# 52 more products with zeros on TensorE, at 18 places of a hand-written order

## The chip, the cores and the metric

The program runs on the 8 cores of one Trainium2 chip. Each core works on one of eight batch elements, and no core waits for another. The metric is the device time in microseconds of the slowest core; the time before is the median of three runs, 412.85 us.

## The reference

Four transformer layers follow one another on x (8, 256, 256), with a conditioning vector (8, 256) and a context (8, 77, 192). Each has self-attention, cross-attention over the context and a feed-forward part, each on a layer norm that the conditioning vector scales and shifts. All have 16 heads; layers 0 and 1 have heads of 64, layers 2 and 3 heads of 16. Layer 0 turns queries and keys by a rotary table. One of the layers, cut:

```python
def _L3_xcond_ref(x, context, time_emb, ...):
    mod = jax.nn.silu(time_emb) @ Wmod + bmod
    sh1, sc1, sh2, sc2, sh3, sc3 = jnp.split(mod, 6, axis=-1)
    h = _ln(x, ln1_w, ln1_b) * (1 + sc1[:, None, :]) + sh1[:, None, :]
    qkv = h @ Wqkv + bqkv
    q, k, v = jnp.split(qkv, 3, axis=-1)
    x = x + _attn(q, k, v) @ Wos + bos
    h = _ln(x, ln2_w, ln2_b) * (1 + sc2[:, None, :]) + sh2[:, None, :]
    x = x + _attn(h @ Wq + bq, context @ Wk + bk, context @ Wv + bv) @ Woc + boc
    h = _ln(x, ln3_w, ln3_b) * (1 + sc3[:, None, :]) + sh3[:, None, :]
    x = x + jax.nn.gelu(h @ W1 + b1, approximate=False) @ W2 + b2
```

## The kernel before

A core keeps its 256 tokens in two tiles of 128 ("tok" 0 and 1) and goes through twelve stages, lettered a to l: self, cross and ff of layer 0 are a, b, c, those of layer 1 d, e, f, and so on. Weights arrive as f32 chunks of 128x1024, and ScalarE and GpSimd (or VectorE) split them into a high and a low f16 part. Activations are split in the same way, so one product is three f16 matmuls (lines 584 to 586: high by high, high by low, low by high). Matmuls write into eight banks of PSUM; banks 6 and 7 gather the output projection of tok 0 and tok 1.

Each engine works through an order written out as text, and semaphores alone keep them together. In PE_TEXT a token names an operation, its stage, an index, the tok and the banks it writes. H turns the normalised x (line 672); q, k, v, K, V, f, g, u are projections; x, y, z are rotary products (line 745); S makes scores (lines 786, 803); T transposes probabilities (line 817); W weighs the values; R turns the heads (line 861); O adds two parts of the output projection. So Ta204 is T of stage a, unit 2, tok 0, into bank 4. The answer to a T or S is taken by ScalarE and VectorE, in orders of their own.

A token that begins with Z computes nothing: Z613 is 13 matmuls of a 128x128 block of zeros with 128x512 zeros into bank 6. For banks 6 and 7 it waits until ScalarE has copied the sum of the stage before out of them (x_copied); for banks 0 to 5 until the bank's last content has been taken. The helper is keep_clock:

```python
def keep_clock(b, n, outs):
    if b < OUT_BANK:
        pe.wait_ge(bank_taken[b], outs)
    elif outs:
        wait_sum_read(b - OUT_BANK, STAGES[outs - 1])
    for _ in range(n):
        nc.tensor.matmul(banks[b][:], zeros[:, 0:P], zeros[:], start=True, stop=True)
```

The order before holds 210 such matmuls, and eight more run ahead of it.

Of the kernel before, what the change touches and what calls it, by code (L numbers as in the profile page):

```python
# [97 lines left out]


PE_TEXT = """  # L100
Z606 qa000 ka001 ka012 xa003 ya004 qa105 ya010 ka101 xa102 ka113 qa015 Sa0041 ya100 ya112 qa113 va011 Sa2045 xa113
Z602 va111 xa014 va000 Ta003 Ta102 Ta204 Z601 va100 Ta305 Sa4032 Wa004 Z603 Ra000 Ta404 Wa103 Sa0151 Oa00 Ra100
Ta503 Sa6024 Oa10 Ta010 Ta115 Nb001 Wa203 Sa2115 Ra202 Ta603 Wa010 Ta704 Oa20 Ta212 Sa4110 Ta315 Z704 Ra014 Z703
Sa6102 Wa301 Kb103 Ta415 Ta514 Ra301 Oa01 Wa110 Ta614 Oa30 Ta712 Wa211 Ra110 Kb005 Ra211 Vb104 Wa312 Oa11 Hb0050
zb103 Ra312 Z601 Oa21 zb001 Oa31 qb004 qb102 Vb000 xb005 Hb0131 Z601 xb104 Z606 Sb002 Sb105 Z603 qb010 qb114 Sb301
Tb003 xb012 Tb105 Sb200 Tb304 xb111 Wb102 Wb005 Sb013 Tb201 Rb100 Sb112 Rb005 Wb304 Z601 Sb211 Wb202 Rb304 Tb010
Tb113 Rb202 Ob00 Tb215 Sb314 Wb111 Ob10 Wb013 Wb210 Ob20 Rb015 Ob30 Rb112 Rb213 Tb314 Z703 Ob01 Wb310 Hc0015 Z401
Ob11 Ob21 Rb314 fc003 Ob31 fc102 Ke100 Ke001 Ve005 Oc00 Hc0143 Oc10 Oc20 Ve102 Oc30 fc011 fc113 Z702 Hd0045 Oc01
Oc11 Oc21 kd102 Oc31 vd101 qd103 kd004 Hd0150 vd002 qd001 kd014 qd010 vd015 Sd0032 Sd2014 kd110 Z602 qd115 Td003
vd111 Td100 Td205 Sd4023 Z601 Wd001 Td300 Sd6045 Rd001 Z601 Td402 Wd100 Td501 Od00 Rd103 Sd0104 Td602 Td705 Z702  # L110
Wd201 Od10 Sd4135 Z701 Td014 Td110 Rd201 Wd302 Z703 Ch005 Sd2121 Rd300 Td413 Td514 Od20 Od30 Sd6105 Wd014 Td212
Td311 Z701 Wd213 Vh005 Rd014 Td610 Td713 Rd212 Wd111 Od01 Wd314 Rd110 Kh003 He0012 Rd314 Od11 Od21 Od31 qe100 qe004
He0112 Se200 Z602 Se004 Z601 qe011 Te202 Te000 qe114 Se011 Se112 We000 Z601 Se314 Te011 Se210 Re002 Z604 We011 Te112
Se104 Re011 Oe00 We200 Te312 We111 Te214 Te100 Re111 Oe01 Se302 We214 We100 We311 Oe11 Re214 Re312 Te301 Re100 Oe21
Re204 Oe31 We302 Oe10 Oe20 Z102 Re301 Hf0104 Z504 Oe30 Z701 gf115 uf112 Hf0010 uf014 gf015 gf000 uf001 gf102 uf105
Of01 Of11 Of21 Of00 Of31 Of10 Of20 Of30 Z001 Hg0104 Z213 Hg0021 kg015 qg010 vg014 kg001 vg002 qg005 Z604 Sg0101
Sg4124 Z613 Tg013 Tg115 Sg2110 Tg412 Z601 Tg513 Sg6145 Wg010 Tg212 Tg311 Sg2003 Wg214 Tg611 Tg715 Sg0040 Wg112 Tg201
Tg303 Wg315 Tg004 Sg6025 Rg013 Wg101 Tg100 Sg4042 Og01 Tg601 Tg703 Wg005 Tg404 Z601 Tg500 Z601 Hh0152 Z605 Wg201
Wg304 qh010 Rg003 Z602 Sh0125 Sh2114 Og00 Z701 Th010 Z705 Th113 Th212 Hh0015 Th314 Z702 Wh113 Wh212 Wh314 qh001
Wh015 Z703 Rh010 Z701 Sh2042 Sh0035 Z704 Oh01 Th201 Th300 Kk004 Th002 Vk003 Wh201 Wh300 Th105 Z601 Wh001 Hi0120  # L120
Wh105 Z604 Rh003 fi015 Oh00 fi111 Z705 Hi0002 Oi01 Oi11 Oi21 fi003 Oi31 fi105 Z602 Oi00 Hj0110 Oi10 Z202 Oi20 Oi30
kj012 vj013 qj015 Z704 Hj0001 Z709 kj002 qj005 vj003 Z603 Sj2101 Sj4025 Z610 Tj214 Tj313 Sj0001 Z603 Tj404 Tj505
Sj4123 Wj110 Tj004 Tj101 Sj2002 Wj205 Tj411 Tj513 Sj6052 Wj004 Tj201 Tj300 Z601 Sj6145 Wj213 Tj601 Tj702 Sj0135
Wj100 Tj612 Tj714 Wj301 Tj013 Rj000 Tj111 Z604 Oj00 Wj015 Wj312 Z703 Rj013 Hk0001 Z704 Oj01 qk004 Z604 Sk2052 Sk0030
Hk0114 Z604 Tk205 Z603 qk011 Wk204 Tk305 Tk002 Z601 Sk0143 Wk301 Z601 Tk105 Wk000 Sk2121 Tk014 Z601 Wk100 Tk115
Rk003 Tk210 Wk012 Z601 Wk114 Ok00 Tk315 Wk213 Z705 Wk312 Z701 Hl0041 Rk010 Z604 Ok01 fl005 fl103 Hl0120 Z610 Ol00
fl011 Ol10 fl114 Ol20 Ol01 Ol30 Ol11 Ol21 Ol31
"""

ACT_TEXT = """  # L130
# [1605 lines left out]
```

## Time and profile before

| what | value |
|---|---|
| median of three runs | 412.85 us (411.52 to 418.11) |
| the profiled execution, its own time | 411.26 us |
| its span on the slowest core (core 4) | 409.3 us |
| spans of the eight cores | 405.6 to 409.3 us |
| TensorE, VectorE, ScalarE, GpSimd busy | 362.5, 317.4, 294.4, 170.4 us |

The span goes from a core's first instruction to its last; 411.26 - 409.3 = 1.96 us of the time lie around it. "PEclk" is the share of the full 2.4 GHz that TensorE's clock was granted: 0.50 is 1.2 GHz. Busy time of TensorE counts a matmul to its modelled end, which lies behind the start of the next, so a row of matmuls is best read by its starts. Bracketed in a row of the timeline stands the idle time of the engine before it and what ended it.

### The profile page before, as it was taken

The numbers are of one execution on the slowest core, as the hardware profiler recorded it, in microseconds if no ns is written. First come the engines' busy times: TensorE is split into PE (matmuls) and PEld (weight loads), VectorE is DVE, ScalarE is ACT, GpSimd is POOL, SyncE is SP. The second block draws the span as 40 slices with busy tenths as digits, with TensorE's granted clock in tenths as the row PEclk, the third lists the DMA queues.
The fourth block names the chain that finished last, engine by engine and source line by source line (L and its number), as shares of the span: only waits on it lengthen the run. The fifth ranks groups of instructions, "written<-read, shape, count | busy, mean of one in ns | idle before, by whom it ended". The sixth has DMA issues, their size and how long they took to land.

```text
span 409.3 us, 11449 instructions; the slowest of 8 cores (405.6 to 409.3 us)
## 1 busy us (share of the span) xinstructions
PE 362.5 (89%) x4312; PEld 264.4 (65%) x4312; DVE 317.4 (78%) x758; ACT 294.4 (72%) x729; POOL 170.4 (42%) x116
## 2 busy tenths in 40 slices
PE   0999689999989899989998997998888988998997
PEld 0664366766768687668777885466666764665666
DVE  4779998999974668999688666999774558997952
ACT  1567499776997997986575583797793777966853
POOL 2499764797479589762000058200060260000000
PEclk9999899999998999999999998999996999999999
DMA  6984662442836646463000015620030000000000
GB/s 150 294 256 119 172 195 98 123 139 75 287 105 206 198 119 187 141 198 117 2 2 2 3 55 130 156 76 2 2 105 2 2 0 2 2 2 2 2 2 27
DMA packets 11781, 38.42 MB, mean 94 GB/s; under 512 B 1303, under 2 KB 2768, under 8 KB 11728
## 3 DMA queue, kind: packets, MB, share of 16 engines
q1 hardware_dynamic: 11728, 37.69, 30.8%
q8 instruction: 36, 0.59, 0.6%
q14 instruction: 17, 0.14, 0.1%
HBM read 37.42 MB, written 0.26 MB: 92 GB/s over the span
## 4 chain that ended last, share of the span: by engine, by line
PE 41%; DVE 23%; ACT 13%; POOL 9%; issue 6%; DMA 4%; SPq 2%; DVEq 0%; ACTq 0%; POOLq 0%
PE bank L584 9%; PE bank L586 7%; PE bank L585 7%; PE bank L664 5%; DVE turned L1158 5%; PE bank L817 5%; DVE neg_max L1350 5%; POOL ff_w L1545 4%; DMA staging<-in_w 4%; ACT probs L1065 4%; PE bank L786 2%; POOL self_w L1545 2%; PE bank L861 2%; ACT ff_w L933 1%; ACT L1115 1%
## 5 line engine op out<-in xcount | busy, mean ns | idle before, releaser
L1065 ACT ACTIVATE probs<-bank,neg_max 128x256 f32<-128x256 f32 (+1 forms) x256 | 83.3, 413 | 19.1 <-DVE neg_max L1350 18.3
L1567 POOL TENSOR_TENSOR rstd<-var_eps,minus_half 128x1 f32<-128x1 f32 x24 | 13.1, 549 | 150.6 <-DVE var_eps L1170 149.1
L1158 DVE TENSOR_TENSOR turned<-bank,turned 128x512 f16<-128x512 f32 (+1 forms) x96 | 63.8, 681 | 5.6 <-ACT turned L1076 5.1
L664 PE MATMUL bank<-zeros 128*128 128x512 f16 x218 | 62.6, 403 | 0.0
L1350 DVE TENSOR_REDUCE neg_max<-bank 128x2 f32<-128x512 f32 (+1 forms) x96 | 57.0, 612 | 5.7 <-PE bank L803 2.1
L817 PE MATMUL bank<-ident,probs 128*128 128x128 f32 (+1 forms) x384 | 56.3, 280 | 5.3 <-DVE ff_w L1256 3.5
L1076 ACT CAST turned<-bank 128x512 f16<-128x512 f32 (+1 forms) x96 | 54.5, 592 | 5.5 <-PE bank L817 5.0
L817 PEld LDWEIGHTS bank<-ident,probs 128*128 128x128 f32 (+1 forms) x384 | 42.5, 144 | 12.6 <-ACT probs L1065 5.4
L1545 POOL TENSOR_TENSOR cross_w<-staging,cross_w 128x1024 f16<-128x1024 f32 (+1 forms) x21 | 43.8, 2085 | 15.3 <-ACT cross_w L933 13.4
L1545 POOL TENSOR_TENSOR self_w<-staging,self_w 128x1024 f16<-128x1024 f32 x18 | 38.3, 2128 | 28.0 <-ACT self_w L933 27.6
L1545 POOL TENSOR_TENSOR ff_w<-staging,ff_w 128x1024 f16<-128x1024 f32 x18 | 38.3, 2130 | 15.6 <-ACT ff_w L933 14.4
L1158 DVE TENSOR_TENSOR tall<-bank,tall 128x256 f16<-128x256 f32 (+1 forms) x50 | 24.9, 503 | 12.6 <-ACT tall L1054 6.9
L664 PEld LDWEIGHTS bank<-zeros 128*128 128x128 f16 x218 | 21.3, 103 | 19.0 <-issue 8.2
L584 PE MATMUL bank<-hidden,ff_w 128*128 128x128 f16 x160 | 29.7, 229 | 0.0
L585 PE MATMUL bank<-hidden,ff_w 128*128 128x128 f16 x160 | 29.6, 229 | 0.0
L586 PE MATMUL bank<-hidden,ff_w 128*128 128x128 f16 x160 | 29.5, 228 | 0.0
L584 PE MATMUL bank<-hidden,self_w 128*128 128x128 f16 x160 | 27.7, 219 | 1.5 <-DVE hidden L1158 1.3
L584 PEld LDWEIGHTS bank<-values,turned 128*128 128x128 f16 x256 | 21.6, 96 | 9.9 <-issue 8.9
L933 ACT CAST self_w<-staging 128x1024 f16<-128x1024 f32 x20 | 20.9, 1047 | 9.6 <-DMA staging<-in_w 9.2
L585 PE MATMUL bank<-hidden,self_w 128*128 128x128 f16 x160 | 27.7, 219 | 0.0
L586 PE MATMUL bank<-hidden,self_w 128*128 128x128 f16 x160 | 27.7, 219 | 0.0
L1555 POOL TENSOR_TENSOR staging<-staging,cond 128x1024 f32<-128x1024 f32 x10 | 23.5, 2355 | 7.7 <-DMA staging<-in_mod_w 6.5
(203 smaller groups left out, 1118.7 us busy)
## 6 DMA issues: line engine op xcount, KB each, us to landing
staging<-in_w SPq DMA_DIRECT2D x58, 512.0 KB, 5.7
staging<-in_mod_w SPq DMA_DIRECT2D x11, 512.0 KB, 4.3
x<-in_x SPq DMA_DIRECT2D x1, 256.0 KB, 2.7
staging<-in_w SPq DMA_DIRECT2D x1, 256.0 KB, 4.3
out_dram<-x SPq DMA_DIRECT2D x2, 128.0 KB, 1.7
cond<-in_cond SPq DMA_DIRECT2D x1, 128.0 KB, 5.6
cos_t<-in_cos_t SPq DMA_DIRECT2D x1, 128.0 KB, 6.9
sin_t<-in_sin_t SPq DMA_DIRECT2D x1, 128.0 KB, 7.8
```

Source lines behind the costliest of these rows:

```text
L584: nc.tensor.matmul(o, left[HI], right[HI], start=start, stop=False)
L585: nc.tensor.matmul(o, left[HI], right[LO], start=False, stop=False)
L586: return nc.tensor.matmul(o, left[LO], right[HI], start=False, stop=stop)
L664: nc.tensor.matmul(banks[b][:], zeros[:, 0:P], zeros[:], start=True, stop=True)
L817: last = nc.tensor.transpose(bank(name)[0:n, i * P:(i + 1) * P], probs[:, ring, i * n:(i + 1) * n], ident[:])
L933: nc.scalar.copy(chunk_out(c, HI), staged(c)).then_inc(weights_high, 1)
L1065: last = nc.scalar.activation(probs[:, n % PROBS, r * w:(r + 1) * w], bank(name, k)[:, r * w:(r + 1) * w], ACT.Exp, bias=neg_max[:, n % 4, ...
L1076: nc.scalar.copy(turned[0:n, UNITS[name] % TURNED, HI], bank(name)[0:n]).then_inc(turned_high, 1)
L1158: return nc.vector.tensor_tensor(o, src, high, ALU.subtract)
L1350: nc.vector.tensor_reduce(neg_max[:, n % 4, 0:st.per], s, AXX, ALU.max, negate=True).then_inc(max_made, 1)
L1545: nc.gpsimd.tensor_tensor(chunk_out(c, LO), staged(c), chunk_out(c, HI), ALU.subtract)\
L1555: nc.gpsimd.tensor_tensor(s, s, cond[:, 0 if c[1] < 2 else 1].unsqueeze(1).to_broadcast([P, 4, D]), ALU.mult).then_inc(mod_multiplied, 1)
```

## The change

In PE_TEXT 52 more matmuls with zeros are put in, and nothing else: new Z tokens in front of twelve operations, and a higher count in six tokens that were there (Z001 becomes Z010, so nine more). No operation changes its place, its banks or its waits. The places are those ahead of which TensorE idled longest in a measured run. By operation that follows: ka001 +1, Ta204 +13, Wa203 +3, xb005 +1, Wb304 +1, Wb310 +2, Hc0015 +1, kd102 +3, Rd201 +4, qe100 +1, Hg0104 +9, Sg6145 +1, Wh001 +5, Hj0001 +3, Sj2101 +1, Sj4123 +1, Rj013 +1, Sk2052 +1.

The lines of the diff run over because the text is wrapped again; cut to the tokens around each edit:

```diff
-Z606 qa000 ka001
+Z606 qa000 Z601 ka001
...
-Ta003 Ta102 Ta204 Z601 va100
+Ta003 Ta102 Z613 Ta204 Z601 va100
...
-Ta115 Nb001 Wa203
+Ta115 Nb001 Z703 Wa203
...
-Vb000 xb005
+Vb000 Z601 xb005
...
-Rb005 Wb304 Z601
+Rb005 Z601 Wb304 Z601
...
-Z703 Ob01 Wb310 Hc0015 Z401
+Z703 Ob01 Z002 Wb310 Z101 Hc0015 Z401
...
-Oc21 kd102
+Oc21 Z203 kd102
...
-Td110 Rd201
+Td110 Z704 Rd201
...
-Od31 qe100
+Od31 Z601 qe100
...
-Of30 Z001 Hg0104 Z213
+Of30 Z010 Hg0104 Z213
...
-Tg513 Sg6145
+Tg513 Z601 Sg6145
...
-Th105 Z601 Wh001 Hi0120 Wh105 Z604 Rh003
+Th105 Z606 Wh001 Hi0120 Wh105 Z604 Rh003
...
-qj015 Z704 Hj0001 Z709 kj002 qj005 vj003 Z603 Sj2101
+qj015 Z707 Hj0001 Z709 kj002 qj005 vj003 Z604 Sj2101
...
-Tj505 Sj4123
+Tj505 Z601 Sj4123
...
-Wj312 Z703 Rj013 Hk0001 Z704 Oj01 qk004 Z604 Sk2052
+Wj312 Z704 Rj013 Hk0001 Z704 Oj01 qk004 Z605 Sk2052
```

## Rows read from the trace of the kernel before

**Rows 1.** The page: busy time by engine, the granted clock, the zero products.

```profile
PE 362.5 (89%) x4312; PEld 264.4 (65%) x4312; DVE 317.4 (78%) x758; ACT 294.4 (72%) x729; POOL 170.4 (42%) x116
...
PEclk9999899999998999999999998999996999999999
...
L664 PE MATMUL bank<-zeros 128*128 128x512 f16 x218 | 62.6, 403 | 0.0
```

**Rows 2.** The cores: span and mean granted clock of two of them.

```profile
core 0: 407.0 us, clock 0.991
...
core 4: 409.3 us, clock 0.978
```

**Rows 3.** Busy time by stretch, core 4: PE, PEld, DVE, ACT, POOL, PEclk, DMA.

```profile
46.90:50.30 3.40, 3.14 (x10) 1.69 (x11) 3.33 (x10) 2.32 (x5) 1.58 (x3) 0.50 0.97 296
118.60:122.00 3.40, 1.87 (x22) 1.26 (x22) 2.60 (x7) 3.03 (x7) 3.22 (x3) 1.00 0.52 166
122.00:125.40 3.40, 3.40 (x26) 2.98 (x24) 1.04 (x4) 2.90 (x6) 3.04 (x3) 0.50 0.56 178
...
248.30:251.70 3.40, 3.40 (x10) 1.21 (x9) 2.97 (x8) 1.12 (x4) 3.40 (x3) 0.50 0.50 152
...
309.70:316.50 6.80, 6.01 (x44) 4.76 (x44) 2.18 (x10) 2.48 (x9) 0.00 (x0) 0.50 0.01 2
```

**Rows 4.** Timeline of TensorE, core 4: start, time, instruction, idle before and releaser.

```profile
47.16 1.09 PE L817 MATMUL bank<-ident,probs 128*128 128x128 f32 x4 [3.45 <-DVE ff_w L1256]
...
120.66 0.44 PE L672 MATMUL bank<-ident,xn 128*128 128x128 f32 x2 [0.53 <-DVE xn L1176]
...
143.06 0.22 PE L584 MATMUL bank<-hidden,self_w 128*128 128x128 f16 x1 [0.97 <-DVE hidden L1158]
...
178.42 0.41 PE L861 MATMUL bank<-ident,heads 128*128 128x128 f32 x2 [1.33 <-DVE heads L1373]
...
247.78 0.44 PE L672 MATMUL bank<-ident,xn 128*128 128x128 f32 x2 [2.33 <-DVE xn L1176]
...
256.75 1.03 PE L664 MATMUL bank<-zeros 128*128 128x512 f16 x4
...
307.54 0.17 PE L584 MATMUL bank<-values_c,turned 77*128 77x17 f16 x1 [1.53 <-issue]
...
310.64 0.68 PE L861 MATMUL bank<-ident,heads 128*128 128x128 f32 x2 [0.79 <-DVE heads L1373]
...
317.41 1.24 PE L664 MATMUL bank<-zeros 128*128 128x512 f16 x5
318.49 0.43 PE L672 MATMUL bank<-ident,xn 128*128 128x128 f32 x2
```

**Rows 5.** Timeline of TensorE, core 1, at four of the same operations.

```profile
119.79 0.44 PE L672 MATMUL bank<-ident,xn 128*128 128x128 f32 x2 [0.53 <-DVE xn L1176]
...
141.69 0.22 PE L584 MATMUL bank<-hidden,self_w 128*128 128x128 f16 x1 [0.97 <-DVE hidden L1158]
...
246.44 0.44 PE L672 MATMUL bank<-ident,xn 128*128 128x128 f32 x2 [2.34 <-DVE xn L1176]
...
254.55 1.03 PE L664 MATMUL bank<-zeros 128*128 128x512 f16 x4
```

**Rows 6.** Timeline of TensorE, core 0: Rh003 and Hi0002.

```profile
310.13 0.69 PE L861 MATMUL bank<-ident,heads 128*128 128x128 f32 x2
...
316.16 0.44 PE L672 MATMUL bank<-ident,xn 128*128 128x128 f32 x2 [0.26 <-DVE xn L1176]
```

**Rows 7.** Timeline of VectorE, core 4, its stop in the stretch behind Ta204.

```profile
51.51 0.69 DVE L1158 TENSOR_TENSOR values<-bank,values 128x512 f16<-128x512 f32 x1 [0.61 <-ACT values L985]
```

**Rows 8.** Timeline of VectorE, core 0, the same stretch.

```profile
51.82 0.69 DVE L1158 TENSOR_TENSOR values<-bank,values 128x512 f16<-128x512 f32 x1 [0.83 <-ACT values L985]
52.83 0.69 DVE L1350 TENSOR_REDUCE neg_max<-bank 128x2 f32<-128x512 f32 x1 [0.33 <-PE bank L803]
```

**Rows 9.** Busy time by stretch, core 0, columns as in rows 3.

```profile
307.80:311.20 3.40, 3.21 (x24) 1.71 (x25) 1.81 (x9) 1.40 (x5) 0.00 (x0) 0.50 0.00 0
```

More of the change, by code:

```diff
@@ L100 @@
 PE_TEXT = """
[L101 to L125, printed above, removed]
@@ L126 @@
-Rk003 Tk210 Wk012 Z601 Wk114 Ok00 Tk315 Wk213 Z705 Wk312 Z701 Hl0041 Rk010 Z604 Ok01 fl005 fl103 Hl0120 Z610 Ol00
-fl011 Ol10 fl114 Ol20 Ol01 Ol30 Ol11 Ol21 Ol31
+Z606 qa000 Z601 ka001 ka012 xa003 ya004 qa105 ya010 ka101 xa102 ka113 qa015 Sa0041 ya100 ya112 qa113 va011 Sa2045
+xa113 Z602 va111 xa014 va000 Ta003 Ta102 Z613 Ta204 Z601 va100 Ta305 Sa4032 Wa004 Z603 Ra000 Ta404 Wa103 Sa0151 Oa00
+Ra100 Ta503 Sa6024 Oa10 Ta010 Ta115 Nb001 Z703 Wa203 Sa2115 Ra202 Ta603 Wa010 Ta704 Oa20 Ta212 Sa4110 Ta315 Z704
@@ new lines @@
+Ra014 Z703 Sa6102 Wa301 Kb103 Ta415 Ta514 Ra301 Oa01 Wa110 Ta614 Oa30 Ta712 Wa211 Ra110 Kb005 Ra211 Vb104 Wa312 Oa11
+Hb0050 zb103 Ra312 Z601 Oa21 zb001 Oa31 qb004 qb102 Vb000 Z601 xb005 Hb0131 Z601 xb104 Z606 Sb002 Sb105 Z603 qb010
+qb114 Sb301 Tb003 xb012 Tb105 Sb200 Tb304 xb111 Wb102 Wb005 Sb013 Tb201 Rb100 Sb112 Rb005 Z601 Wb304 Z601 Sb211
+Wb202 Rb304 Tb010 Tb113 Rb202 Ob00 Tb215 Sb314 Wb111 Ob10 Wb013 Wb210 Ob20 Rb015 Ob30 Rb112 Rb213 Tb314 Z703 Ob01
+Z002 Wb310 Z101 Hc0015 Z401 Ob11 Ob21 Rb314 fc003 Ob31 fc102 Ke100 Ke001 Ve005 Oc00 Hc0143 Oc10 Oc20 Ve102 Oc30
@@ new lines @@
+fc011 fc113 Z702 Hd0045 Oc01 Oc11 Oc21 Z203 kd102 Oc31 vd101 qd103 kd004 Hd0150 vd002 qd001 kd014 qd010 vd015 Sd0032
+Sd2014 kd110 Z602 qd115 Td003 vd111 Td100 Td205 Sd4023 Z601 Wd001 Td300 Sd6045 Rd001 Z601 Td402 Wd100 Td501 Od00
+Rd103 Sd0104 Td602 Td705 Z702 Wd201 Od10 Sd4135 Z701 Td014 Td110 Z704 Rd201 Wd302 Z703 Ch005 Sd2121 Rd300 Td413
+Td514 Od20 Od30 Sd6105 Wd014 Td212 Td311 Z701 Wd213 Vh005 Rd014 Td610 Td713 Rd212 Wd111 Od01 Wd314 Rd110 Kh003
+He0012 Rd314 Od11 Od21 Od31 Z601 qe100 qe004 He0112 Se200 Z602 Se004 Z601 qe011 Te202 Te000 qe114 Se011 Se112 We000
@@ new lines @@
+Z601 Se314 Te011 Se210 Re002 Z604 We011 Te112 Se104 Re011 Oe00 We200 Te312 We111 Te214 Te100 Re111 Oe01 Se302 We214
+We100 We311 Oe11 Re214 Re312 Te301 Re100 Oe21 Re204 Oe31 We302 Oe10 Oe20 Z102 Re301 Hf0104 Z504 Oe30 Z701 gf115
+uf112 Hf0010 uf014 gf015 gf000 uf001 gf102 uf105 Of01 Of11 Of21 Of00 Of31 Of10 Of20 Of30 Z010 Hg0104 Z213 Hg0021
+kg015 qg010 vg014 kg001 vg002 qg005 Z604 Sg0101 Sg4124 Z613 Tg013 Tg115 Sg2110 Tg412 Z601 Tg513 Z601 Sg6145 Wg010
+Tg212 Tg311 Sg2003 Wg214 Tg611 Tg715 Sg0040 Wg112 Tg201 Tg303 Wg315 Tg004 Sg6025 Rg013 Wg101 Tg100 Sg4042 Og01 Tg601
@@ new lines @@
+Tg703 Wg005 Tg404 Z601 Tg500 Z601 Hh0152 Z605 Wg201 Wg304 qh010 Rg003 Z602 Sh0125 Sh2114 Og00 Z701 Th010 Z705 Th113
+Th212 Hh0015 Th314 Z702 Wh113 Wh212 Wh314 qh001 Wh015 Z703 Rh010 Z701 Sh2042 Sh0035 Z704 Oh01 Th201 Th300 Kk004
+Th002 Vk003 Wh201 Wh300 Th105 Z606 Wh001 Hi0120 Wh105 Z604 Rh003 fi015 Oh00 fi111 Z705 Hi0002 Oi01 Oi11 Oi21 fi003
+Oi31 fi105 Z602 Oi00 Hj0110 Oi10 Z202 Oi20 Oi30 kj012 vj013 qj015 Z707 Hj0001 Z709 kj002 qj005 vj003 Z604 Sj2101
+Sj4025 Z610 Tj214 Tj313 Sj0001 Z603 Tj404 Tj505 Z601 Sj4123 Wj110 Tj004 Tj101 Sj2002 Wj205 Tj411 Tj513 Sj6052 Wj004
@@ L128 @@
+Tj201 Tj300 Z601 Sj6145 Wj213 Tj601 Tj702 Sj0135 Wj100 Tj612 Tj714 Wj301 Tj013 Rj000 Tj111 Z604 Oj00 Wj015 Wj312
+Z704 Rj013 Hk0001 Z704 Oj01 qk004 Z605 Sk2052 Sk0030 Hk0114 Z604 Tk205 Z603 qk011 Wk204 Tk305 Tk002 Z601 Sk0143
+Wk301 Z601 Tk105 Wk000 Sk2121 Tk014 Z601 Wk100 Tk115 Rk003 Tk210 Wk012 Z601 Wk114 Ok00 Tk315 Wk213 Z705 Wk312 Z701
+Hl0041 Rk010 Z604 Ok01 fl005 fl103 Hl0120 Z610 Ol00 fl011 Ol10 fl114 Ol20 Ol01 Ol30 Ol11 Ol21 Ol31
 """
```

## The prediction

> **What bounds the kernel now.** I read the page first: TensorE is busy 89% of the span, VectorE 78%, ScalarE 72%, and the line of the granted clock is at 9 or more in nearly every slice [rows 1]. The reader is to see two things. The 89% hold 62.6 us of products with zeros (218 of them), so TensorE is busier than its useful work asks. And the clock is granted almost always, so that what it can still give back is small. The view of the cores puts a size on that: core 4 ended last, at 409.3 us with a mean clock of 0.978, core 0 at 407.0 with 0.991 [rows 2].
>
> The busy times by stretch then show where core 4 loses its clock: at 0.50 in 46.9 to 50.3, in 122.0 to 125.4, in 248.3 to 251.7, and in 309.7 to 316.5 [rows 3]. TensorE was busy 1.87 of 3.40 us in the stretch ahead of the fall at 122.0. The timeline of TensorE shows what lies ahead of each fall: 3.45 us idle up to 47.16; 0.53 us up to 120.66, the last of several short gaps; 2.33 us up to 247.78; 1.53 us up to 307.54 [rows 4]. Core 1 had the same 0.53 and 2.34 us idle and went on at the pace of the higher clock: its rows are the undisturbed pace of the same operations [rows 5]. So a gap makes a fall possible, and where on the core's time it lies decides.
>
> **The change part by part.** Nothing is removed or moved. 52 products of 512 columns are put in, each in front of an operation that waited. One costs what the rows of zeros at full clock say: five of them start at 317.41 and the operation behind them at 318.49, so (318.49 - 317.41) / 5 = 0.216 us each [rows 4]. All 52 are 11.2 us of TensorE, if nothing hid them.
>
> What hides them is the idle time at each place. The four largest additions: 13 x 0.216 = 2.81 us into 3.45 idle (Ta204), 9 x 0.216 = 1.94 into 2.33 (Hg0104), 5 x 0.216 = 1.08 into 1.53 (Wh001), 4 x 0.216 = 0.86 into 1.33 (Rd201) [rows 4]. Thirteen other places repeat a pattern, one to three zeros into half a us to one us of idle time; two of them stand for it, Hc0015 (0.53 - 0.22 = 0.31 us left at 120.66) and kd102 (0.97 - 0.65 = 0.32 left at 143.06) [rows 4]. The eighteenth place, in front of ka001 near 18 us, has no idle time on core 4. I take 0 for it (the next long wait of TensorE, 3.45 us at 47.16, absorbs it) and 0.2 us, one zero, as its upper bound.
>
> The waits that the zeros bring are not late ones: tokens Z6 and Z7 wait for a copy of the stage before, Z002, Z101, Z203 and Z010 for a bank that the operation behind them wants as well, and whose last user was seven or more operations earlier. If a zero were late, the operation would start right behind it: at 318.49 it did, with no idle, after five zeros that the fall before had made late [rows 4]. So the price of lateness is the overlap alone.
>
> What the operations wait for is named in the rows: ff_w, xn, hidden and heads, all made by VectorE. Filling a gap moves none of them [rows 4]. The gain can come from the clock alone. On core 4, fall by fall:
> - 47: TensorE runs the values' product at half clock, ScalarE gets it late, and VectorE, which works without a break on both sides, stands still for 0.61 us. That is what comes back. On core 0 it is 0.83 + 0.33 = 1.16 us [rows 7, 8].
> - 122: from 120.66 to 143.06 core 4 needs 22.40 us; core 1, without the fall, 141.69 - 119.79 = 21.90. So 0.50 us [rows 4, 5].
> - 248: 256.75 - 247.78 = 8.97 us against 254.55 - 246.44 = 8.11 on core 1. So 0.86 us [rows 4, 5].
> - 310: 318.49 - 310.64 = 7.85 us against 316.16 - 310.13 = 6.03 on core 0, which is 1.82 us [rows 4, 6]. Core 0 had the lower clock itself until 311.2 [rows 9], some 1.1 us of that stretch. Half of it at most, 0.5 us, is lost there, nothing at least; I take 0.3.
>
> Core 4: 0.61 + 0.50 + 0.86 + 1.82 + 0.3 = 4.1 us, from 409.3 to 405.2. Core 0 has only the first and the last: 1.16 + 0.3 = 1.5 us, from 407.0 to 405.5. The other six ended before core 4 and lose to falls of the same kind; I take it that none lands behind core 0. The slowest core is then at 405.5: 3.8 us less span.
>
> A rule of the Trainium skill speaks against most of this. First the row: 2.33 us of idle time ahead of 247.78 were enough for the clock to go to 0.50 at 248.3, and short gaps, with 1.87 us busy of 3.40, were enough at 122.0 [rows 3, 4]. TensorE: Matmul & The Clock Gate, section Why this matters for your kernels, asks only that there be no idle gap of TensorE longer than about 3 us. By that rule only the gap of 3.45 us matters, and core 4 would gain 0.6 us. The trace does not agree; the rule is kept as a rival below.
>
> **The rivals.**
> - Forecast (0.70): on all cores the falls go, with perhaps one left. Span 405.5 us, and with what lies around it, 411.26 - 409.3 = 1.96, a time of 407.5. The fall at 310 is the one I trust least: behind the filled gap come short products and 0.79 us idle up to 310.64, which gets no zeros [rows 4]. If it stays on one slow core, it costs up to 1.8 us. The profiled execution was also the best of those shown (median 412.85, 1.6 us above it). For both together I add 0.8 and forecast 408.3.
> - Only the long gap counts (0.08): the other falls depend on something else, such as the mere count of products. Core 4 gains 0.61 us, the time is 410.7 (times shown: to 412.2). The rule of the Trainium skill named above (TensorE: Matmul & The Clock Gate) would make it so. Against it: the falls behind 2.33 us and less [rows 4].
> - The falls move (0.12): zeros repair these places, and since each core runs through its later stages 1 to 3 us earlier, the clock falls behind other gaps, above all in the small-head stages after 250, where short products run with short gaps and most places get nothing. Three such falls at 0.5 to 0.9 us each on the slowest core take 1.5 to 2.7 us back: 409.0 to 410.2.
> - Slower than before (0.05): a waiting operation is taken up late when zeros have just run in front of it. It decides from 0.21 us a place on (3.8 us over 18 places); one whole zero of 0.216 each is 3.9 us and cancels the gain, two are 7.8 us and give 407.5 + 7.8 = 415.3. Against it: the operation at 318.49 started one slot behind the last zero.
> - More than forecast (0.05): the fall near 47 hides more than VectorE's idle time shows, because half clock for 3.4 us can cost TensorE itself 1.7 us there. Core 0 then gains up to 0.5 us more, and with 0.5 instead of 0.3 for its fall at 308 the time is 407.5 - 0.7 = 406.8.
>
> **How the numbers follow.** The range goes from 406.3 (the last case, and 0.5 us for a faster start than core 0 had) to 412.0 (the falls move, or only the long gap counts, measured in an execution like the median one before). It leaves out the slower case and the worst of the spread, under 2 in 10. A change of 2%, about what a measurement of this kernel can tell from no change, is 8.3 us: 404.6 or 421.1. Core 4's whole loss to the clock, at 0.978 mean, is 2 x 0.022 x 409.3 = 18 us at half clock, at most 9 us of work, and that only if TensorE were the bound throughout. So faster by over 2% needs nearly all of that: 0.04. Slower by over 2% needs 2.5 zeros' worth of delay at each place: 0.03. Within 2%: 0.93.
>
> **What would show it.** Right: in the changed kernel the view of the cores has a mean clock of 0.99 or more on each core; 13 zeros run from about 43.6, the idle time ahead of Ta204 is 0.4 to 0.8 us instead of 3.45, and ahead of Hg0104 about 0.4 instead of 2.33; the 22.40, 8.97 and 7.85 us of core 4 are 21.9, 8.1 and 5.7 to 6.0; VectorE has no stop near 51; the span is 405 to 406. Wrong: an operation with zeros in front that starts later against VectorE's result than now; a clock of 0.50 in a stretch that has it now at 1.00; or the distances above unchanged with the clock at full.

## The result, and the profile after

| | before | after |
|---|---|---|
| median of 12 runs each | 412.69 us | 409.89 us |
| ratio, with its 95% interval | | 0.9957 (0.9938 to 0.9976) |
| the profiled execution's own time | 411.26 us | 410.7 us |
| its span on the slowest core | 409.3 us (core 4) | 408.6 us (core 3) |
| mean of its eight spans | 407.2 us | 405.6 us |

The change made the kernel faster by 0.4%, some 1.8 us; forecast were 408.3 us and a gain of 1.1%. The measured 409.89 lies inside the range of 406.3 to 412.0. (The ratios, and the means over executions below, leave disturbed executions out; they lift the median of before, so the ratio is nearer to 1 than the quotient of the medians.)

The view of the cores of the kernel after answers to [rows 2]:

```profile
core 0: 404.0 us, clock 1.000
core 1: 407.5 us, clock 1.000
core 2: 404.4 us, clock 1.000
core 3: 408.6 us, clock 0.996
core 4: 406.3 us, clock 1.000
core 5: 403.7 us, clock 1.000
core 6: 404.7 us, clock 0.996
core 7: 405.7 us, clock 1.000
```

The clock is at 0.996 or more on all eight, and core 4, which ended last before, gained 3.0 us. Of these 1.1 lie ahead of Ta204, where the start of that operation differs by some 1.5 us between the cores in both kernels. The spans now differ by 4.9 us instead of 3.7, and they do so at the same clock: cores 1 and 5, both at 1.000, end 3.8 us apart, of which 1.4 lie ahead of Ta204 and 2.4 behind it. Something other than the clock now takes part in setting the end.

The page of the kernel after, with the lines of [rows 1]:

```profile
PE 368.3 (90%) x4364; PEld 265.0 (65%) x4364; DVE 316.9 (78%) x758; ACT 294.0 (72%) x729; POOL 170.4 (42%) x116
...
PEclk9999999998999999999999999999999999999999
...
L664 PE MATMUL bank<-zeros 128*128 128x512 f16 x270 | 73.4, 388 | 0.0
```

The 52 zeros are there (270 instead of 218). The timeline of TensorE on core 4, after, at the places of [rows 4]:

```profile
42.80 2.75 PE L664 MATMUL bank<-zeros 128*128 128x512 f16 x12
46.07 0.63 PE L817 MATMUL bank<-ident,probs 128*128 128x128 f32 x4 [0.53 <-DVE ff_w L1256]
...
245.11 2.32 PE L664 MATMUL bank<-zeros 128*128 128x512 f16 x10
...
247.83 0.44 PE L672 MATMUL bank<-ident,xn 128*128 128x128 f32 x2 [0.40 <-DVE xn L1176]
...
309.81 0.44 PE L861 MATMUL bank<-ident,heads 128*128 128x128 f32 x2 [0.79 <-DVE heads L1373]
...
315.51 0.44 PE L672 MATMUL bank<-ident,xn 128*128 128x128 f32 x2 [0.26 <-DVE xn L1176]
```

The gap ahead of Ta204 is 0.53 us instead of 3.45, that ahead of Hg0104 0.40 instead of 2.33, and both operations still wait for the same result of VectorE: no zero is late. The four matmuls of Ta204 take 0.63 us instead of 1.09, those of Rh003 0.44 instead of 0.68: that is the clock. And 315.51 - 309.81 = 5.70 us is the distance from Rh003 to Hi0002 that was 7.85.

To find where the rest went I matched TensorE's matmuls with the order in PE_TEXT, and took the distance between the starts of the same two operations on every core. In us, cores 0 to 7:

```
                           before                                            after
Ta204  to Wa103    7.84 7.84 7.27 7.38 7.25 7.57 7.84 7.84    6.48 on all
zb103  to xb005    7.99 7.78 7.79 7.79 7.78 7.78 7.79 7.79    8.35 8.86 7.79 9.24 9.55 7.81 7.87 8.96
xb005  to Wb304   16.04 on all, to 0.04                      16.04 on all but core 3: 16.91
Hc0015 to Hd0045  17.70 on all but cores 3, 4: 17.97, 17.96  17.70 on all
vd111  to Rd201   17.12 on all but core 0: 17.35             17.12 18.43 17.12 18.60 17.21 17.11 17.12 17.12
Hg0104 to Sg0101   9.37 9.37 10.24 10.23 10.23 10.24 9.37 9.37   9.37 on all
Rh003  to Hi0002   6.03 6.40 7.00 6.47 7.85 6.93 6.36 6.36    5.69 on all but core 6: 7.12
Hi0002 to Ol31    87.30 to 87.38                             87.29 to 87.42
```

Four rows show what the zeros were forecast to do. Two rows, zb103 to xb005 and vd111 to Rd201, are longer in this execution, on five and on two cores, and their excess over 7.80 and 17.13 us adds up to 0.41 us over the eight cores before and to 8.89 us after. Core 3 has the largest sum of the two, 2.9 us, and ended last. Between Ta204 and Ol31, the last operation of the order, the fastest core after needs 354.20 us and core 3 357.90; the difference of 3.7 us is 1.4 + 0.9 + 1.5 us from the second, third and fifth row.

What stands in the second row is told by the chain that ended last, after, core 3 (start, length, what):

```profile
79.48 2.11 POOL ff_w L1545
81.66 5.44 DMA staging<-in_w
87.20 1.05 ACT self_w L933
...
88.69 0.43 ACT keys_c L977
89.15 0.07 DVE keys_c L1158
...
90.15 0.69 DVE ff_w L1243
90.84 0.61 DVE by_sin L1243
91.49 1.54 PE bank L745 x2
```

And by the timelines of ScalarE, VectorE and TensorE on that core:

```profile
87.20 1.05 ACT L933 CAST self_w<-staging 128x1024 f16<-128x1024 f32 x1 [1.70 <-DMA staging<-in_w]
...
89.15 0.97 DVE L1158 TENSOR_TENSOR keys_c<-bank,keys_c 64x308 f16<-64x308 f32 x2 [1.49 <-ACT keys_c L977]
...
91.49 1.54 PE L745 MATMUL bank<-by_sin,rot_m 128*128 128x512 f32 x2 [1.86 <-DVE by_sin L1243]
```

GpSimd is done with a staging slot at 81.59; the load of weight chunk 26, part of the self-attention weights of stage d, starts at 81.66 and lands 5.44 us later. ScalarE has the cast of that chunk in its queue ahead of the second half of stage b's keys, and stands in front of it for 1.70 us. The weights themselves are not wanted yet, but the keys behind them are: VectorE stands for 1.49 us, and TensorE for 1.86 us in front of xb005. On core 3 the clock then fell as well (0.54 in the stretch behind):

```profile
88.40:91.80 3.40, 1.54 (x7) 0.73 (x6) 2.61 (x5) 2.33 (x4) 3.22 (x3) 1.00 0.01 2
91.80:95.20 3.40, 3.40 (x7) 1.37 (x6) 3.40 (x6) 1.33 (x3) 2.19 (x2) 0.54 0.00 0
```

The fifth row has the same cause with chunk 50, timeline of ScalarE, core 3:

```profile
165.02 0.86 ACT L1065 ACTIVATE probs<-bank,neg_max 128x256 f32<-128x256 f32 x2
167.79 1.05 ACT L933 CAST self_w<-staging 128x1024 f16<-128x1024 f32 x1 [1.91 <-DMA staging<-in_w]
```

How the load differs is seen by the eight cores. Issue and landing of chunk 26, from the trace's records of the DMA queue and its semaphore (us):

```
core                    0     1     2     3     4     5     6     7
before  issued       83.1  81.8  81.6  82.3  82.7  81.6  81.6  83.3
        to landing    4.2   3.6   3.5   3.5   3.5   3.5   3.5   3.8
after   issued       80.4  82.0  81.1  81.7  80.9  80.5  80.1  81.3
        to landing    4.5   5.1   3.5   5.4   5.7   3.6   3.7   5.2
```

Seven of eight cores issue it earlier, by 0.5 to 2.7 us, but on cores 1, 3, 4 and 7 it takes 1.3 to 2.3 us longer. Busy times by stretch of core 3, after (last three columns: clock, busy share of the DMA engines, GB/s):

```profile
82.00:83.00 1.00, 1.00 (x8) 0.68 (x7) 0.97 (x5) 0.60 (x1) 1.00 (x1) 1.00 0.00 0
83.00:84.00 1.00, 0.99 (x10) 0.58 (x8) 1.00 (x3) 1.00 (x4) 1.00 (x1) 1.00 0.38 45
84.00:85.00 1.00, 1.00 (x9) 0.74 (x7) 1.00 (x5) 0.75 (x4) 1.00 (x2) 1.00 0.88 205
85.00:86.00 1.00, 1.00 (x18) 0.97 (x16) 0.89 (x4) 0.49 (x2) 1.00 (x1) 1.00 0.85 213
86.00:87.00 1.00, 1.00 (x21) 1.00 (x19) 0.93 (x4) 0.00 (x0) 0.20 (x1) 1.00 0.98 385
```

And of core 5, after, where the same load is through in 3.6 us:

```profile
81.00:82.00 1.00, 1.00 (x8) 0.58 (x5) 0.97 (x4) 0.50 (x1) 1.00 (x1) 1.00 0.68 86
82.00:83.00 1.00, 0.99 (x9) 0.68 (x8) 0.89 (x3) 1.00 (x3) 1.00 (x2) 1.00 0.84 303
83.00:84.00 1.00, 1.00 (x8) 0.70 (x8) 1.00 (x5) 0.81 (x4) 1.00 (x1) 1.00 1.00 406
```

The load of core 3 begins later behind its issue, and then runs for two microseconds at 205 and 213 GB/s, where core 5 had 303 and 406. That the loads of the eight cores hinder one another would fit these rows, but it is not shown: each core's times count from its own start, and no run here separates the causes of a slow load.

### The profile page after: what moved, and what is told of

Same layout as the page of the kernel before. It is cut to its first block, busy times and chain, and to the rows that moved or that the text cites. A ratio compares the mean times of both kernels' runs of the same rounds, so it can differ in the third digit from the quotient of the medians.

```text
span 408.6 us, 11553 instructions; the slowest of 8 cores (403.7 to 408.6 us)
## 1 busy us (share of the span) xinstructions
PE 368.3 (90%) x4364; PEld 265.0 (65%) x4364; DVE 316.9 (78%) x758; ACT 294.0 (72%) x729; POOL 170.4 (42%) x116
## 4 chain that ended last, share of the span: by engine, by line
PE 39%; DVE 23%; ACT 13%; POOL 12%; issue 6%; DMA 5%; SPq 2%; ACTq 0%; DVEq 0%; POOLq 0%
PE bank L584 8%; PE bank L586 6%; PE bank L585 6%; DMA staging<-in_w 5%; DVE turned L1158 5%; PE bank L817 5%; POOL ff_w L1545 5%; DVE neg_max L1350 4%; PE bank L664 4%; ACT probs L1065 4%; POOL self_w L1545 3%; PE bank L786 3%; POOL cross_w L1545 2%; PE bank L861 2%; ACT ff_w L933 1%
## 5 line engine op out<-in xcount | busy, mean ns | idle before, releaser
L664 PE MATMUL bank<-zeros 128*128 128x512 f16 x270 | 73.4, 388 | 0.0
L664 PEld LDWEIGHTS bank<-zeros 128*128 128x128 f16 x270 | 25.9, 100 | 22.0 <-issue 5.7
L584 PE MATMUL bank<-hidden,ff_w 128*128 128x128 f16 x160 | 27.4, 219 | 0.0
L586 PE MATMUL bank<-hidden,ff_w 128*128 128x128 f16 x160 | 27.4, 219 | 0.0
L585 PE MATMUL bank<-hidden,ff_w 128*128 128x128 f16 x160 | 27.4, 219 | 0.0
```

Source lines behind the costliest of these rows:

```text
L584: nc.tensor.matmul(o, left[HI], right[HI], start=start, stop=False)
L585: nc.tensor.matmul(o, left[HI], right[LO], start=False, stop=False)
L586: return nc.tensor.matmul(o, left[LO], right[HI], start=False, stop=stop)
```

## The experiments

The expectations weigh mainly two readings of the missing gain. W: a weight chunk that lands no earlier takes the gain back where ScalarE's or GpSimd's queue stands in front of it. Its rivals: falls of the clock that stay or move decide, or the zeros themselves delay something (Z). Below, "waits" are the excess defined above, summed over eight cores of the profiled execution. Each ratio is against executions of the kernel before on the same chip, measured beside it; so ratios of different experiments also differ by that sample, and where two variants are compared with each other their own medians are given.

**One part alone, and all but that part.** The 13 zeros ahead of Ta204, which fill the longest gap:

```diff
-Ta003 Ta102 Ta204 Z601 va100
+Ta003 Ta102 Z613 Ta204 Z601 va100
```

> The kernel before plus the 13 zeros in front of Ta204 and nothing else. Theory W (weight chunks): the fall near 47 us goes and the stretch from Ta204 to Wa103 shrinks from 7.25 to 7.84 us to about 6.5, but the cores then come earlier to the weight chunk that ScalarE waits for near 86 us, and Hb0131/xb005 comes late instead: the stretch from zb103 to xb005 grows from 7.8 to 8.3 us or more on several cores. Ratio to before 0.998 to 1.000. Theory Z (the zeros in front of an operation delay it): there is no zero in front of xb005 here, so that stretch stays 7.8 and the whole 0.8 to 1.2 us arrives: ratio 0.997 to 0.998.

Ratio 1.0012 (0.9988 to 1.0035): no gain, though the distance from Ta204 to Wa103 is 6.48 us on all cores. The waits were 6.01 us. Two cores also have a fall near 380 us, where no core had one before (88.3 us from Hi0002 to Ol31 instead of 87.3), and three have one near 122. ScalarE on the slowest core of this run, core 4:

```profile
88.75 1.04 ACT L932 CAST self_w<-staging 128x1024 f16<-128x1024 f32 x1 [0.91 <-DMA staging<-in_w]
```

The other way round, the changed kernel without these 13:

> The changed kernel without the 13 zeros in front of Ta204 (39 of the 52 stay). Theory W: the fall near 47 us is back, the wait for the chunk near 86 us is small on most cores (the stretch from zb103 to xb005 7.8 to 8.0), and nearly all of the gain stays: ratio 0.996 to 0.998. Theory Z: the stretch from zb103 to xb005 still shows 8.3 us or more, as its zero is there, and with 0.8 to 1.2 us less gained the ratio is 0.998 to 1.000.

Ratio 0.9986 (0.9964 to 1.0008), and the waits were there too, 6.10 us, with the clock falling again between 45 and 49 us. By W this kernel should have kept most of the gain and had few waits. That is a miss: the waits do not need the 13 zeros, and both numbers are what Z expected. It pointed to the waits as something that changes from execution to execution; the last executions below bear on that.

**The late places alone.** Z001 becomes Z010 ahead of Hg0104, and Z601 becomes Z606 ahead of Wh001: 14 zeros, both behind the places of the two waits.

> The kernel before plus only the 9 zeros in front of Hg0104 and the 5 in front of Wh001 (14 of the 52). The falls near 248 and 306 us go. Theory W: they are worth 0.86 and 0.3 to 1.8 us on the cores that had them, behind the last weight chunk that anything waits for, so they carry most of the measured gain: ratio 0.995 to 0.997. Theory Z: no zero delays an operation before 245 us, so the kernel is faster than the changed one: ratio 0.993 or lower.

Ratio 0.9955 (0.9928 to 0.9982), by its ratio as much as the 52; by the medians, 410.66 against 409.89 us, somewhat less. Waits 3.62 us, though nothing is changed in this kernel ahead of 245 us: this much the unchanged order can have too. Hg0104 to Sg0101 9.37 us on all cores; Rh003 to Hi0002 5.87 in the mean, as with all 52.

**Do the zeros next to the waits cause them?** The changed kernel without Z601 ahead of xb005 and Z704 ahead of Rd201:

> The changed kernel without the one zero in front of xb005 and without the four in front of Rd201. Theory W: nothing changes but for idle time that is no longer filled: the stretch from zb103 to xb005 is still above 8.3 us on several cores, ratio 0.995 to 0.997, as the changed kernel. Theory Z: both stretches return to 7.8 and 17.1 us and the slowest core gains over 1 us on the changed kernel: ratio 0.992 to 0.994.

Waits 9.50 us, up to 9.65 us from zb103 to xb005 and 20.26 from vd111 to Rd201 on one core: with no zero next to them they are as large. So these zeros do not cause them, and Z falls for these two places. The ratio, 0.9938 (0.9908 to 0.9969), lies where Z expected it, but the median, 410.09 us, is that of the changed kernel (409.89): nothing was gained by leaving the zeros out.

**Take the waits away.** From the sixth chunk on only half of each is loaded, and in the place of the missing half stands what an earlier chunk left there (so the output is not the reference's); every instruction of the compute engines stays.

```diff
-sp.dma_start(staged(c), src).then_inc(chunk_in[slot_of(c)], 16)
+dst = staged(c)
+if n >= SLOTS:
+    half = chunk_columns(c) // 2
+    dst, src = dst[:, 0:half], src[:, 0:half]
+sp.dma_start(dst, src).then_inc(chunk_in[slot_of(c)], 16)
```

In the order of before, and in that of after:

> The kernel before, but each weight and modulation chunk after the first five is loaded to its first half of the columns alone (half the bytes; the other half of the slot keeps old values, so the output is not the reference's). It takes the waits for chunks away and leaves all engine work. Theory W (chunk waits set the slowest core): the waits near 90 us (zb103 to xb005 over 7.8) and near 170 us (vd111 to Rd201 over 17.1) vanish on all cores, and the kernel is faster by 0.5 to 2 us. Theory P (those waits are small in the kernel before, and the measured gain is small because the falls cost less than the timelines say): time within 0.5 us of the kernel before.

> The changed kernel with the same half-size chunk loads as the light kernel before (the output is not the reference's for the same reason). Theory W: with no chunk to wait for, the removed falls arrive in full: this is 3 to 4 us faster than the light kernel before, 0.985 to 0.990 of the kernel before. Theory P: the distance between the two light kernels is the same 1.8 us as between the kernels themselves.

Ratios 0.9925 (0.9896 to 0.9955) and 0.9871 (0.9841 to 0.9901). In both, zb103 to xb005 is 7.8 us and vd111 to Rd201 17.12 on every core, while a stretch without waits keeps its length (xb005 to Wb304 16.04). A third stretch shortens with them: Wa103 to zb103, 28.80 and 28.60 us in the mean with full loads, is 28.20 to 28.23 on every core in both. Two things follow. Late chunks cost the kernel before some 3 us on its slowest core (412.65 against 409.88), more than the 0.5 to 2 expected, and they cost the kernel after about as much (409.89 against 407.47). And with no such waits the 52 zeros are worth 409.88 - 407.47 = 2.4 us, not the 3 to 4 expected.

The same light loads with one part of the zeros each:

> The light kernel before (chunk loads of half size, so the output is not the reference's) plus the 13 zeros in front of Ta204 alone. Theory W: without chunk waits the 1.1 us that the fall near 47 us costs a core on average arrive: ratio 0.989 to 0.991, against 0.9925 of the light kernel before. Rival (the gain at 47 us is lost to something other than the chunks, as it was in the full kernel): 0.992 to 0.993.

> The light kernel before plus only the 9 zeros in front of Hg0104 and the 5 in front of Wh001 (the output is not the reference's). It prices the two late falls with no chunk wait in play: Rh003 to Hi0002 5.69 us on six or more cores, Hg0104 to Sg0101 9.37 on all; ratio 0.990 to 0.992. If the late falls carry the whole gain as in the full kernel, it is as fast as the light changed kernel, 0.987 to 0.988.

The 13 zeros: 0.9922 (0.9895 to 0.9950), no different from the 0.9925 without them, where W expected 0.989 to 0.991: a second miss of W. The 14 late ones: 0.9903 (0.9877 to 0.9928). So even without late chunks the time of the slowest core doesn't show the 1.1 us that every core gains at Ta204; the mean from Ta204 to Ol31 went from 355.51 to 355.03 only, since in this execution the falls at 122, 248 and 307 cost 0.2 us more each in the mean (the last two 9.57 and 6.57 us instead of 9.37 and 6.35; at 122 five cores had one instead of two), and the slowest cores were among those that had them. Whether the 13 zeros bring such falls about or chance does is not shown by one execution each. The late zeros take these falls away and draw the cores together: 354.5 to 355.2 us.

**The fall that stays.** In the profile after, core 6 has its clock at 0.50 from 306.9:

```profile
303.50:306.90 3.40, 2.17 (x31) 1.26 (x32) 2.54 (x12) 1.15 (x5) 0.00 (x0) 1.00 0.00 0
306.90:310.30 3.40, 3.40 (x28) 2.73 (x28) 0.64 (x3) 0.68 (x3) 0.00 (x0) 0.50 0.02 5
```

It costs 7.12 - 5.69 = 1.4 us, and lies at the 0.79 us of idle time ahead of Rh003 that the prediction named. Two more zeros there:

```diff
-Z606 Wh001 Hi0120 Wh105 Z604 Rh003
+Z606 Wh001 Hi0120 Wh105 Z606 Rh003
```

> The changed kernel with two more zeros in front of Rh003 (Z604 becomes Z606), where 0.95 us between the last zero and Rh003 stayed idle. Theory F (a fall near 307 to 310 us is left on one to three of eight cores, and costs its core 1.3 us): no core has it any more, the stretch from Rh003 to Hi0002 is 5.69 us on all eight, and the slowest core gains 0.3 to 1 us on the changed kernel: ratio to before 0.992 to 0.995. Rival (the late fall is hidden behind the chunk waits of other cores, which end last): ratio as the changed kernel, 0.9957.

Timeline of TensorE of this run, core 6:

```profile
306.30 1.46 PE L664 MATMUL bank<-zeros 128*128 128x512 f16 x6
...
308.11 0.44 PE L861 MATMUL bank<-ident,heads 128*128 128x128 f32 x2 [0.35 <-DVE heads L1373]
```

The fall is gone on all eight cores (5.69 us each). It was left on 11 of 56 cores in the seven profiled kernels that have the zeros ahead of Wh001 but only four ahead of Rh003, and on none of the 24 cores of the three with six. Ratio 0.9928 (0.9904 to 0.9951); the median, 409.72 us, is only 0.2 us below the changed kernel's, so most of the distance between the two ratios lies in the samples of before.

**Move the casts behind what they hold up.** First attempt, with the orders of after and of before. ScalarE's order, then GpSimd's:

```diff
-zb10 c26 zb00 c27 Vb00 Aa01 xb00
+zb10 zb00 c26 Vb00 Aa01 c27 xb00
...
-Ed30 c50 Td30 Ed40 Rd00 Ed50 Td40 Ed60 Ed70
+Ed30 Td30 Ed40 Rd00 Ed50 Td40 Ed60 c50 Ed70
```

```diff
-m1.1 c25 c26 Pb01 c27 Xb00
+m1.1 c25 Pb01 c26 c27 Xb00
...
-m2.1 c50 m2.2 c51
+m2.1 m2.2 c50 c51
```

> The changed kernel with the casts of the two late chunks moved behind work that is ready: on ScalarE chunk 26 behind zb00, chunk 27 behind Aa01, chunk 50 behind Ea60 of stage d; on GpSimd the power for stage b, tok 1 ahead of chunk 26 and the last modulation product of layer 2 ahead of chunk 50. Nothing computed changes. Theory W: the waits near 90 and 170 us shrink to at most 0.3 us on every core, the slowest core is at 404 to 406 us of span, ratio to before 0.985 to 0.991. Theory P: no change against the changed kernel beyond 0.5 us, ratio 0.995.

> The kernel before with the same moves of chunk casts and no new zeros. Theory W: it gains what chunk waits cost the kernel before, 0.5 to 1.5 us (ratio 0.996 to 0.999), less than the two changes together, since the falls of the clock stay. Theory P: ratio 1.000.

Ratios 0.9973 (0.9950 to 0.9997) and 1.0031 (1.0003 to 1.0058): worse than without the move. The waits at xb005 were smaller (zb103 to xb005 at most 8.34 and 8.02 us), but xb005 to Wb304 took 17.25 us on all cores instead of 16.04, and vd111 to Rd201 17.6 instead of 17.12. Timeline of TensorE, first of the two, core 0:

```profile
96.45 0.24 PE L584 MATMUL bank<-keys_c,queries 128*128 128x154 f16 x1 [1.28 <-POOL queries L1576]
```

I had put chunk 27 too late on ScalarE; GpSimd takes it ahead of the queries (Xb00), and so the scores waited 1.28 us for GpSimd. Mended, with both chunks right behind the keys, and chunk 50 behind Ed40; and then with the first of the two moves alone. Both hold the two more zeros ahead of Rh003:

```diff
-zb10 c26 zb00 c27 Vb00 Aa01 xb00
+zb10 zb00 c26 c27 Vb00 Aa01 xb00
...
-m1.1 c25 c26 Pb01 c27
+m1.1 c25 Pb01 c26 c27
```

> The kernel of the run above, with the chunk casts moved less far than in the first try: on ScalarE chunks 26 and 27 behind zb00 and chunk 50 behind Ea40 of stage d; on GpSimd the power for stage b, tok 1 ahead of chunk 26, and the last modulation product of layer 2 ahead of chunk 50. Theory W (chunk waits on the queue of ScalarE cost the slowest core some 3 us): zb103 to xb005 stays under 8.3 and vd111 to Rd201 under 17.5 us on all cores, xb005 to Wb304 stays 16.04, ratio 0.988 to 0.992. Rival (each place behind which the cast could go has its own successor that then waits, as in the first try): one of these stretches grows by 0.5 us or more on all cores, ratio 0.994 or higher.

> The mended kernel with its first move alone (casts of chunks 26 and 27 behind zb00, the power for stage b, tok 1 ahead of chunk 26); chunk 50 and the modulation product are back at their old places. If the move of chunk 50 costs the 0.7 us between vd111 and Rd201, that stretch is 17.12 us again on most cores, with 17.5 or more on one or two that wait for the chunk. The slowest core then gains 0 to 0.7 us on the mended kernel: ratio 0.989 to 0.992.

Ratios 0.9912 (0.9889 to 0.9935) and 0.9913 (0.9878 to 0.9947), medians 408.69 and 409.12 us. Both beat the kernel before, and both lie below the change as it was made (409.89 us, 0.9957 with 0.9938 to 0.9976), by 1.2 and 0.8 us of median. In the first the move of chunk 50 made vd111 to Rd201 longer on all cores (17.8 us, the rival's sign), and yet it is no slower. A delay that all cores share costs its own 0.7 us, while one that strikes some of them can cost its largest; that this evens out here is argued, not shown. In the second all cores take 17.12 us there, at most 8.26 from zb103 to xb005, and no core has a fall between Ta204 and Ol31. But four cores lose 0.2 to 1.3 us between Rd201 and Hg0104 (up to 70.68 us, where 69.36 is the rule and the light loads have at most 69.38 on every core): a fourth stretch with such waits, which neither move touches. Four of its cores:

```profile
core 0: 405.9 us, clock 1.000
core 1: 403.7 us, clock 1.000
core 2: 406.3 us, clock 1.000
core 3: 403.6 us, clock 1.000
```

And the timelines of ScalarE and VectorE of this run on core 3, where the stops were:

```profile
83.68 1.71 ACT L977 CAST keys_c<-bank 64x308 f16<-64x308 f32 x4 [0.20 <-DVE bank L1258]
85.41 1.99 ACT L933 CAST self_w<-staging 128x1024 f16<-128x1024 f32 x2
...
85.55 1.96 DVE L1158 TENSOR_TENSOR keys_c<-bank,keys_c 64x308 f16<-64x308 f32 x4
```

From Ta204 to Ol31 the eight cores now take 354.33 to 355.41 us, 1.1 us apart instead of 3.7. What is left between their spans comes mostly from ahead of Ta204.

Is it the move or the zeros? The first move alone, in the order of before:

> The kernel before with the first move alone and no new zeros. If the chunk near 86 us costs the slowest core of the kernel before too, ratio 0.996 to 0.999; if it matters only where the falls are gone, ratio 1.000. The distance to the mended kernel with the zeros (0.989 to 0.992) is then what 54 zeros are worth once this wait is out of the way.

Ratio 0.9987 (0.9956 to 1.0019): nothing. The zeros alone bring 0.4%, the move alone nothing that can be told from zero, and together (with the two zeros at Rh003) they bring 0.9%. How much of the 0.9 is the move's is not shown: without it, with the same zeros, the ratio was 0.9928, and the medians are 409.72 without and 409.12 us with it.

**How lucky was the execution the forecast rests on?** Two more executions of the kernel before, unchanged:

> The kernel before, another execution. Lucky base: the sum over the eight cores of what zb103 to xb005 takes over 7.78 and vd111 to Rd201 over 17.12 is above 2 us here (it was 0.4 us in the execution the prediction was made from, 10 us in the changed kernel). Caused by arriving earlier: it stays under 1 us.

> The kernel before, a third execution; the same two expectations: above 2 us for the lucky base, under 1 us if only the changed kernel has these waits.

Waits of 2.15 and 2.27 us, against 0.41 in the profiled one; that is just over the 2 us expected. So the base was lucky. Does arriving earlier at a load also make the waits longer? The four profiled kernels with the 13 zeros ahead of Ta204, full loads and unmoved casts had 8.89, 6.01, 9.50 and 3.20 us. The four executions with the order of before up to Rd201 (the three above and the one with the late zeros alone) had 0.41, 2.15, 2.27 and 3.62, and the kernel with the other 39 zeros but the clock still falling near 47 had 6.10. The groups overlap, so this is a hint and no more. The light loads speak against it as the reason for the small gain. Over executions, in us (the mean core's span is the mean of the eight):

```
                                     n    slowest core's span   mean core's span
before, beside the experiments      77    410.5                 407.6
after                               12    407.9                 405.1
before, light loads                  6    407.5                 405.8
after, light loads                   5    405.1                 404.1
```

Late loads cost the slowest core 3.0 us before and 2.8 us after; no growth by the change is seen. With full loads the slowest core lies 2.9 us behind the mean of the eight before and 2.8 after, with light loads 1.7 and 1.1.

The mean and the slowest core's distance from Ta204 to Ol31, one profiled execution each (us):

```
                              mean    slowest   waits, eight cores
before                       357.19   358.62    0.41
before, a second time        357.25   358.50    2.15
before, a third time         357.35   358.71    2.27
13 zeros at Ta204            357.36   359.56    6.01
after                        355.60   357.90    8.89
after, 2 more at Rh003       354.95   357.38    3.20
the same, keys first         354.71   355.41    1.10
before, light loads          355.51   356.13    none
after, light loads           354.20   355.31    none
```

## Why the prediction was right and wrong

**That the gaps hide all 52 zeros: right.** The operations behind them wait for the same results of VectorE as before, and the stretches without a fall or a late chunk have their old length to within 0.1 us. (Late loads lengthen Wa103 to zb103 by some tenths from core to core in both kernels, and Rd201 to Hg0104 on one core of each: 69.95 us on core 5 before, 69.86 on core 4 after, where 69.36 is the rule.) VectorE has no stop near 51 on core 4. The rival "slower than before" fell with it: no place shows the 0.21 us from which it would decide.

**That the gain comes from the clock alone, and the falls go: right.** Of the falls at 47, 122, 248 and 310 none is left on core 4, and between 40 and 400 us all eight cores together have two, where they had 22. The prices by fall: at 248, 0.86 forecast and 10.23 - 9.37 = 0.86 measured. At 47, 0.61 on core 4 and 1.16 on core 0 forecast, 7.25 - 6.48 = 0.77 and 7.84 - 6.48 = 1.36 measured; more than VectorE's stops show, as the fifth case had it, though by 0.2 us and not by 0.5. At 310, 1.82 + 0.3 forecast, 7.85 - 5.70 = 2.15 measured. At 122, 0.50 forecast, 0.26 measured from Hc0015 to Hd0045 and 22.69 - 22.43 = 0.26 behind it. So core 4 got 0.77 + 0.52 + 0.86 + 2.15 = 4.3 us from its clock, where 4.1 was forecast.

**"Only the long gap counts": wrong.** The long gap filled alone brought 1.0012 of the time before, and the gaps of 2.33 and 1.53 us without it 0.9955. From Hg0104 to Sg0101 all four cores that had a fall there shortened, and from Rh003 to Hi0002 seven of eight, by filling gaps of 2.33 and 1.53 us. The rule of the Trainium skill (TensorE: Matmul & The Clock Gate, section Why this matters for your kernels) is to have no idle gap of TensorE longer than about 3 us. These runs do not agree with it as a sufficient one.

**The failed step: "I take it that none lands behind core 0. The slowest core is then at 405.5".** The sum had only terms of the clock. It took late loads at nothing, and ended with all cores close together. In the executions, late loads cost the slowest core of the kernel after 2.8 us: its span is 407.9 us in the mean with full loads and 405.1 with light ones. The 405.5 of the sum is near the slowest core without late loads, and the 407.47 us measured with light loads is the 407.5 that the sum gave before the 0.8 us were added.

The runs do not show this wait as a result of the change: the kernel before pays 3.0 us for the same loads. So a forecast of the gain should have had it on both sides. The change takes 2.5 us off the mean core (407.6 to 405.1) and 2.6 off the slowest (410.5 to 407.9). The sum took 3.8 off the slowest, since it gave the slowest core of one execution all that its own falls had cost and let nothing else keep a core behind. (The 1.8 us of the result rest on the few executions of before measured with it; against the 77 executions it is 412.48 - 409.90 = 2.6. Both are well short of the forecast, 412.85 - 408.3 = 4.55.)

In the two profiled executions, one with nearly no late chunk and one with several, the terms can be read singly. Up to Wa103 every core gained 0.8 to 1.4 us, 1.13 in the mean; at xb005 five of eight were 0.4 to 1.8 us slower, and at Rd201 two were 1.3 and 1.5 slower, since ScalarE's queue stood in front of a chunk. In the mean, from Ta204 to Ol31:

```
Ta204 to Wa103     7.61 -> 6.48   -1.13
Hg0104 to Sg0101   9.80 -> 9.37   -0.43
Rh003 to Hi0002    6.67 -> 5.87   -0.80
Wa103 to zb103    28.80 -> 28.60  -0.20
fall at 122 and small rest        -0.20
zb103 to xb005     7.81 -> 8.55   +0.74
xb005 to Wb304    16.05 -> 16.15  +0.10
vd111 to Rd201    17.15 -> 17.48  +0.33
sum, on unrounded times           -1.59  (357.19 -> 355.60)
```

Against 2.8 us gained in the mean stand 1.2 of late chunks. Core 3 has 1.45 + 0.87 + 1.48 = 3.8 us of them and ended at 408.6, where 405.5 was forecast.

**The base, a second error.** The 0.8 us stood for a fall that stays and for an execution that was the best shown. The first was right: the fall at 307 stayed on core 6, at 1.4 us. The second was too little. That execution had nearly none of the late chunks that the light loads price at 3 us: its slowest span of 409.3 is 1.2 below the mean of 77. And its slowest core was the one that the clock had cost most, 4.3 us from Ta204 to Ol31, where the mean core lost 2.7. Its own 411.26 fell to 410.7 in the profiled execution after, and its eight spans by 1.5 us in the mean.

**The rival "the falls move"** gave nearly the right time, 409.0 to 410.2, by the wrong mechanism. Its one case in the kernel after is core 3 at 92.1, and that fall stands behind a late chunk.

Two things stay open: what makes one load of 512 KB take 3.5 us and the next 5.7, and whether the earlier arrival makes such loads more frequent at all.

## What to carry to other kernels

Before you add up what a filled gap gives back, read several executions of the kernel before, and look for waits that strike some cores and not others: here loads of weights. The time is that of the slowest core, so such waits stay in it whatever the change does, and one profile can be nearly free of them. Forecast the gain of the mean core, and give the slowest core's distance to it a term of its own. In an in-order queue, placing a cast of weights behind the work that is wanted sooner takes a late load out of that work's way (alone it gained nothing measurable here, 0.9987). But make sure that no other queue takes that cast ahead of something urgent: that cost 1.2 us on every core.

## What the hardware showed that I had not expected

- The same load of 512 KB took 3.5 to 5.7 us at the same place of the program, and 2.6 to 3.2 with half the bytes; in one slow case, issued at 81.7, no byte moved from 82 to 83, and from 84 to 86 the rate was 205 and 213 GB/s, where core 5 had 303 and 406.
- Idle times of 0.45, 0.27 and 0.79 us among short products were enough for the clock to fall to 0.50 near 307 on some cores, and two zeros that brought the 0.79 down to 0.35 kept it at 1.00 on all eight, and on all 24 cores of the three kernels that have them.
- The fall near 47 costs 0.8 to 1.4 us by core in one and the same execution, for gaps of 3.3 to 3.5 us: 7.25 to 7.38 us from Ta204 to Wa103 where the clock fell up to 0.3 us ahead of Ta204's start (cores 2, 3, 4), 7.57 where it fell 0.5 behind it (core 5), and 7.84 where it fell 1.1 to 1.8 behind it (cores 0, 1, 6, 7).
